# Score operands taken from whole transposes and spread to head rows through DRAM, second query copy on the scalar engine

**Trace summary.** The page is one execution under the profiler, slowest core; times in us unless marked ns, Lnnn a source line. Parts: engine busy times, 40 slices in busy tenths (PEclk is TensorE's granted clock), DMA queues, the critical chain, the costliest instruction groups (busy, mean ns, idle before and its releaser), DMA issues.

```text
span 235.9 us, 6341 instructions
## 1 busy us (share of the span) xinstructions
PE 212.9 (90%) x2411; PEld 141.3 (60%) x2413; DVE 170.9 (72%) x416; ACT 141.5 (60%) x224; POOL 115.4 (49%) x185
## 2 busy tenths in 40 slices
PE   8668799999999999998988999999999698899992
PEld 2235566666676666666665667776666365566651
DVE  6997799999999899998899597633699822333421
ACT  3225799889878798788697683842732262234211
POOL 1674356577766576755212200178745005855540
PEclk9999999999999999999999999999999999999998
DMA  6990000000000000000000000395910049596001
GB/s 193 268 264 12 4 0 7 6 3 3 4 0 3 3 3 4 0 4 4 3 3 0 3 3 0 89 232 139 232 35 0 0 97 224 133 227 134 19 26 44
DMA packets 17097, 14.30 MB, mean 61 GB/s; under 512 B 5018, under 2 KB 12781, under 8 KB 17069
## 3 DMA queue, kind: packets, MB, share of 16 engines
q1 hardware_dynamic: 16774, 13.48, 24.3%
q10 hardware_dynamic: 294, 0.44, 0.5%
HBM read 12.73 MB, written 1.18 MB: 59 GB/s over the span
## 4 chain that ended last, share of the span: by engine, by line
PE 48%; DVE 31%; issue 7%; DMA 5%; ACT 4%; SPq 1%; POOL 1%; DVEq 0%; ACTq 0%; POOLq 0%
DVE negmax L631 14%; PE bank_av L1408 5%; PE bank_st L1408 4%; PE bank_av L1235 4%; DMA cb<-combine_scratch 3%; PE bank_s L1167 3%; PE bank_t L1385 3%; PE bank_t L1180 3%; PE bank_t L1387 2%; PE bank_t L1386 2%; PE bank_t L1208 2%; PE bank_s L1385 2%; PE bank_s L1387 2%; PE bank_s L1386 2%; DVE q2T L624 2%
## 5 line engine op out<-in xcount | busy, mean ns | idle before, releaser
L631 DVE TENSOR_REDUCE negmax<-bank_s 128x6 f32<-128x768 f32 x64 | 60.8, 950 | 5.9 <-PE bank_s L1196 5.1
L1026 ACT ACTIVATE prob<-bank_st 128x768 f32<-128x768 f32 x64 | 52.1, 814 | 11.5 <-PE bank_st L1224 10.1
L557 POOL TENSOR_TENSOR hid<-u,cb 128x512 f32<-128x512 f32 x32 | 40.6, 1282 | 37.4 <-DMA cb<-combine_scratch 19.8
L1020 ACT COPY qkT<-bank_t 128x1024 bf16<-128x1024 bf16 x32 | 32.3, 1008 | 7.1 <-PE bank_t L1180 7.1
L1167 PE MATMUL bank_s<-maskb 64*128 64x128 bf16 x256 | 18.4, 219 | 11.2 <-DVE negmax L631 9.5
L951 DVE SCALAR_TENSOR_TENSOR u<-bank_t,bcol,s 128x512 f32<-128x512 f32 x18 | 13.5, 749 | 20.6 <-ACT s L1110 17.6
L1110 ACT ACTIVATE s<-bank_t,bcol 128x512 f32<-128x512 f32 x18 | 12.4, 687 | 24.7 <-PE bank_t L1387 24.7
L476 POOL TENSOR_SCALAR qcat<-negmax 128x8 bf16<-128x8 f32 x28 | 6.5, 234 | 35.8 <-DVE negmax L638 35.8
L1167 PEld LDWEIGHTS bank_s<-maskb 64*128 64x128 bf16 x256 | 8.3, 94 | 25.4 <-issue 23.0
L1110 ACT ACTIVATE s<-bank_s,bcol 128x512 f32<-128x512 f32 x17 | 11.7, 687 | 18.9 <-PE bank_s L1387 18.8
L951 DVE SCALAR_TENSOR_TENSOR u<-bank_s,bcol,s 128x512 f32<-128x512 f32 x17 | 12.7, 748 | 13.1 <-ACT s L1110 7.5
(11 more groups left out here) (184 smaller groups left out, 528.1 us busy)
## 6 DMA issues: line engine op xcount, KB each, us to landing
cb<-combine_scratch SPq DMA_DIRECT2D x32, 256.0 KB, 5.8
w<-We_in SPq DMA_DIRECT2D x3, 512.0 KB, 3.9
y_out<-w SPq DMA_DIRECT2D x4, 256.0 KB, 4.6
xs<-x_in SPq DMA_DIRECT2D x1, 896.0 KB, 7.0
cs<-ctx_in SPq DMA_DIRECT2D x1, 896.0 KB, 9.7
maskf<-masks_in ACTq DMA_DIRECT2D x1, 320.0 KB, 4.0
w<-ws_in SPq DMA_DIRECT2D x3, 64.0 KB, 3.7
xs<-x_in SPq DMA_DIRECT2D x1, 128.0 KB, 3.0
```

Source lines behind the costliest of these rows:

```text
L557: g.tensor_tensor(hid[:, r % H_BUFS, :], u[:, c % U_BUFS, :], cb[:, part % CB_BUFS, r % CB_STEP, :], ALU.mult).then_inc(hid_done, 1)
L631: v.tensor_reduce(negmax[:, j % 2, 2 * a:2 * a + 2, :], bank_s[:, :, 0:3 * P].rearrange("p h (n s) -> p h n s", s=P), AX_X, ALU.max, negat ...
L1020: s.copy(qkT[:, j, :, :], ps_t).then_inc(qk_ready, 1)
L1026: s.activation(prob[:, j % 2, 2 * a:2 * a + 2, :], bank_st[:, :, 0:3 * P], ACT.Exp).then_inc(exp_done, 1)
```

**Timings so far.**

| what | value |
|---|---|
| time, median of 3 runs | 237.23 us (237.04 to 238.23) |
| time of the profiled execution / its span | 237.65 us / 235.9 us |
| busy in the span: PE, DVE, ACT, POOL | 212.9, 170.9, 141.5, 115.4 us |
| busy in the 20 us from 55 to 75 us: PE, DVE, ACT, POOL | 18.81, 19.10, 17.04, 12.80 us |
| mean share of the 16 DMA engines from 55 to 75 us | 0.01 |
| granted clock of TensorE, 0 to 180 us | 1.00 |
| chain of waits over the span: PE, DVE, issue, DMA, ACT | 48%, 31%, 7%, 5%, 4% |

**Reference program.**

```
q = layernorm(x); k = v = ctx_1024            # 16 heads of 8 channels
scores = einsum('bhtd,bhsd->bhts', qh, kh) / sqrt(8)
attn = softmax(scores + alibi_bias)           # -inf above the diagonal
x = x + tanh(g_xattn) * einsum('bhts,bhsd->bhtd', attn, vh)
x = x + tanh(g_ffn) * ffn(layernorm(x))       # 16 experts, top 2, one shared
```

**Modification.** Batch 0 is built as before. From batch 1 on, `build_k`, `transposed` and `operands` are gone. Query and key tiles are transposed whole in fp32 (four 128x128 transposes a batch), ScalarE copies them from PSUM as fp32 (`wideT`) and as bf16 (the high piece), GpSimd makes the remainder and the two lower pieces in this layout, SyncE writes the pieces to a DRAM tensor in 12 transfers a batch, one for each block of 8 rows of a head, and reads them back in two transfers a batch into `qkT`, which has two buffers now. The rows of positions and slopes of `qkT` are copied once from its buffer 0 to buffer 1. GpSimd still builds `qcat` for the second transposes. `second_q` moves from VectorE to ScalarE. The `u` buffers of the experts' layer lie partly in `prob` and `qkT`.

```diff
-U_BUFS = 13
+U_OWN = 2
+U_BUFS = U_OWN + 4 + 8
+PIECES = 3
+Q_PIECES = (0, 0, 0, 1, 1, 2)
+K_PIECES = (2, 0, 1, 0, 1, 0)
+WRITES = len(Q_PIECES) + len(K_PIECES)
+HIGH_WRITES = (Q_PIECES + K_PIECES).count(0)
 ...
+            def write_rows(b, piece):
+                for which, order in enumerate((Q_PIECES, K_PIECES)):
+                    for c, source in enumerate(order):
+                        if source == piece:
+                            rows = rows_dram[b % 2, c * DH:(c + 1) * DH, :, which, :].rearrange("d h n -> h d n")
+                            sp.dma_start(rows, pieces[:, piece, which, :]).then_inc(
+                                high_rows_out if piece == 0 else rows_out, 16)
+            def read_rows(b):
+                for p in range(2):
+                    source = rows_dram[b % 2, :, p:H:2, :, :].rearrange("r x w n -> r x (w n)")
+                    sp.dma_start(qkT[p * ROWS:p * ROWS + QK, b % 2, :, :, :].rearrange("r j a n -> r (j a) n"),
+                                 source).then_inc(qk_in[b % 2], 16)
+            for b in range(1, B):
+                if b > 2:
+                    sp.wait_ge(qk_in[b % 2], 32 * ((b - 1) // 2))
+                sp.wait_ge(wide_out, 4 * b)
+                write_rows(b, 0)
+                if b == 1:
+                    sp.wait_ge(qk_ready, UPB)
+                    for p in range(2):
+                        fixed = slice(p * ROWS + QK, p * ROWS + K_ST)
+                        sp.dma_start(qkT[fixed, 1, :, :, :], qkT[fixed, 0, :, :, :]).then_inc(fixed_rows, 16)
+                sp.wait_ge(middle_done, b)
+                write_rows(b, 1)
+                sp.wait_ge(low_done, b)
+                write_rows(b, 2)
+                sp.wait_ge(high_rows_out, 16 * HIGH_WRITES * b)
+                sp.wait_ge(rows_out, 16 * (WRITES - HIGH_WRITES) * b)
+                wait(sp, st_done, 2 * UPB * (b - 1))
+                read_rows(b)
 ...
+            def wide_rest(b):
+                pool.wait_ge(wide_out, 4 * b)
+                g.tensor_tensor(wrest[:, :, :], wideT[:, :, :], pieces[:, 0, :, :], ALU.subtract).then_inc(rest_done, 1)
+            def wide_middle(b):
+                pool.wait_ge(rest_done, b)
+                wait(pool, rows_out, 16 * (WRITES - HIGH_WRITES) * (b - 1))
+                g.tensor_scalar(pieces[:, 1, :, :], wrest[:, :, :], 1.0, 1.0, ALU.mult, ALU.mult).then_inc(middle_done, 1)
+            def wide_low(b):
+                pool.wait_ge(middle_done, b)
+                g.tensor_tensor(pieces[:, 2, :, :], wrest[:, :, :], pieces[:, 1, :, :], ALU.subtract).then_inc(low_done, 1)
 ...
+                    if j == 0 and b == 0:
+                        wide_rest(1)
+                    if j == 0 and exists(b + 1):
+                        wide_middle(b + 1)
+                        wide_low(b + 1)
+                    if j == 0 and exists(b + 2):
+                        power(b + 2)
                     if j in (1, 2) and exists(b + 1):
                         build_q(b + 1, 1 - odd, j - 1)
                     if j == 3 and exists(b + 2):
-                        build_k(b + 2, odd, 0)
-                        power(b + 2)
+                        wide_rest(b + 2)
 ...
-            def second_q(b, j):
-                n = UPB * b + j
-                dve.wait_ge(t2_done, n + 1)
-                if j == 0:
-                    wait(dve, xt_done, b - 2)
-                if j == 1:
-                    wait(dve, logit_done, min(b - 2, EARLY_LOGITS))
-                wait(dve, st_done, 2 * n - 2)
-                v.tensor_copy(q2T[:, j % 2, :, :], ps_t2).then_inc(q2_ready, 1)
 ...
+            def second_q(b, j):
+                n = UPB * b + j
+                act.wait_ge(t2_done, n + 1)
+                if j == 0:
+                    wait(act, xt_done, b - 2)
+                if j == 1:
+                    wait(act, logit_done, min(b - 2, EARLY_LOGITS))
+                wait(act, st_done, 2 * n - 2)
+                s.copy(q2T[:, j % 2, :, :], ps_t2).then_inc(q2_ready, 1)
 ...
+            def wide_copies(b, which):
+                act.wait_ge(wide_done, 4 * (b - 1) + 2 * (2 - which))
+                wait(act, rest_done, b - 1)
+                wait(act, high_rows_out, 16 * HIGH_WRITES * (b - 1))
+                source = ps_wide[min(b, 2) - 1][:, which, :]
+                s.copy(wideT[:, which, :], source).then_inc(wide_out, 1)
+                s.copy(pieces[:, 0, which, :], source).then_inc(wide_out, 1)
 ...
+                    if b == 0 and j == 0:
+                        wide_copies(1, 1)
+                        wide_copies(1, 0)
                     if exists(eb):
                         exponent(eb, ej, 1)
+                    if exists(pb):
+                        second_q(pb, pj)
+                    if exists(b + 2) and j in (2, 3):
+                        wide_copies(b + 2, 3 - j)
 ...
+            def wide_transposed(b, which):
+                source = qhat[:, b % 2, :, :] if which == 0 else cs[:, TPB * b:TPB * (b + 1), :]
+                if which == 0:
+                    pe.wait_ge(qhat_ready, b + 1)
+                else:
+                    pe.wait_ge(cr_in, 16)
+                if b == 1 and which == 1:
+                    pe.wait_ge(tg_ready, 1)
+                if b == 2 and which == 1:
+                    pe.wait_ge(qk_ready, UPB)
+                wait(pe, wide_out, 4 * (b - 1) + 2 * (1 - which))
+                for t in range(TPB):
+                    transpose(ps_wide[min(b, 2) - 1][:, which, t * P:(t + 1) * P], source[:, t, :], ident).then_inc(wide_done, 1)
             def scores(b, j, a):
                 n = UPB * b + j
-                pe.wait_ge(qk_ready, n + 1)
+                if b == 0:
+                    pe.wait_ge(qk_ready, j + 1)
+                else:
+                    pe.wait_ge(qk_in[b % 2], 32 * ((b + 1) // 2))
+                if b == 1:
+                    pe.wait_ge(fixed_rows, 32)
 ...
-                    if exists(b) and exists(nb):
-                        if nb == 1 and nj == 0:
-                            pe.wait_ge(consts_set, 2)
-                        transposed(nb, nj, odd if j < UPB - 1 else 1 - odd)
+                    if b == 0 and j < UPB - 1:
+                        transposed(j + 1)
+                    if b == 0 and j == 0:
+                        wide_transposed(1, 1)
+                        wide_transposed(1, 0)
                     if isinstance(b, int) and b == 0 and j < 3:
                         keep_warm(3)
                     if exists(ob):
 ...
                     if exists(eb):
                         scores_t(eb, ej, 1)
                     if exists(pb):
+                        if pb == 1 and pj == 0:
+                            pe.wait_ge(consts_set, 2)
                         second(pb, pj, odd if j > 0 else 1 - odd)
+                    if exists(b + 2) and j in (2, 3):
+                        wide_transposed(b + 2, 3 - j)
 ...
```

More of the change, by code:

```diff
@@ L189, in program @@
         rstd = sb("rstd", [P, TPB])
-        qhat = sb("qhat", [P, TPB, D])
+        qhat = sb("qhat", [P, 2, TPB, D])
+        wideT = sb("wideT", [P, 2, SEQ])
+        wrest = sb("wrest", [P, 2, SEQ])
+        pieces = sb("pieces", [P, PIECES, 2, SEQ], BF16)
         qrest = sb("qrest", [P, TPB * H, DH])
@@ L193, in program @@
         qcat = sb("qcat", [P, 2, TPB, H, ROWS], BF16)
-        kcat = sb("kcat", [P, 2, TPB, H, ROWS], BF16)
+        kcat = sb("kcat", [P, TPB, H, ROWS], BF16)
         vcat = sb("vcat", [P, 2, TPB, H, QUAD])
-        qkT = sb("qkT", [P, UPB, 2, 2 * SEQ], BF16)
+        qkT_store = sb("qkT", [P, 2 * UPB * TG])
+        qkT = qkT_store[:, :].bitcast(BF16).rearrange("p (f j a n) -> p f j a n", f=2, j=UPB, a=2)
         q2T = sb("q2T", [P, 2, 2, SEQ], BF16)
@@ L240, in program @@
         s1 = sb("s1", [P, SLOTS, TG])
-        u = sb("u", [P, U_BUFS, TG])
+        u_own = sb("u", [P, U_OWN, TG])
+        probs = prob[:, :, :, :].rearrange("p j h n -> p (j h n)")
+        u = ([u_own[:, n, :] for n in range(U_OWN)] + [probs[:, n * TG:(n + 1) * TG] for n in (0, 1, 2, 5)]
+             + [qkT_store[:, n * TG:(n + 1) * TG] for n in range(2 * UPB)])
         hid = sb("hid", [P, H_BUFS, TG])
@@ L252, in program @@
         ps_t = bank_t[:, 0, :].bitcast(BF16).rearrange("p (a n) -> p a n", a=2)
+        ps_wide = [bank[:, 0, :].rearrange("p (w n) -> p w n", w=2) for bank in (bank_ot, bank_t)]
         ps_t2 = bank_t2[:, 0, 0:SEQ].bitcast(BF16).rearrange("p (a n) -> p a n", a=2)
@@ L283, in program @@
         q_step, k_step = sem("q_step"), sem("k_step")
+        wide_done, wide_out = sem("wide_done"), sem("wide_out")
+        rest_done, middle_done, low_done = sem("rest_done"), sem("middle_done"), sem("low_done")
+        high_rows_out, rows_out = sem("high_rows_out"), sem("rows_out")
+        fixed_rows = sem("fixed_rows")
+        qk_in = [sem("qk_in%d" % n) for n in range(2)]
```

(68 more changed lines are left out.)

40 lines of the change are left out of this document (14 added, 26 removed).

**Outcome.** Run time went up by 12.3%.

The changed kernel takes 266.3 us (264.45 to 268.4, 4 runs) against 237.13 us beside it: 12.3% slower, ratio 1.1229 with an interval of 1.114 to 1.132. The profiled execution took 268.08 us, its span is 266.2 us. Two single executions further down (271.05 and 249.93 us) stood over 1.5% above the fastest of their kernel and are left out of the medians given there.

A forecast was written before the change was run, and what follows sets the result against it. The prediction took attention to be bound by its fullest engines, with the experts' stage unchanged. Sum: 237.2 - 8 (shorter units) + 8 (wait before batch 1) + 2 (later batches) = 239 us, range 231 to 247.

The forecast's parts named there:

- A unit of about 3.4 us, 0.3 us less, over 28 units 8 us: Attention stage: with ScalarE then fullest at some 3.15 us, a unit falls from 3.68 to about 3.4 us, saving 8 us.
- ScalarE keeps its load: Attention unit on ScalarE: the 1.01 us copy goes; second query copy, 0.59 us, and wide copies, 0.37 us, replace it.
- Everything stands for about 8 us: Before batch 1's first scores: TensorE, in order, waits for rows through DRAM until 35 to 36 us, adding 8 us.
- May cost 0 to 1.5 us each; I take 2 us in all: Later batches: DRAM write and read take about 13 us, nearly the batch's own 13.6, adding 2 us in all.

**Why the prediction was wrong.**

**The measured cause.** The kernel is 29.2 us slower (266.3 against 237.1) mainly because the score operands come through DRAM by a path of 17.1 us, longer than a batch, and TensorE, in order, stands for it. With all transfers sent but TensorE waiting for none of them the kernel took 246.7 us: 19.6 us are the wait, with the low clock behind it. With the transfers gone too it took 242.9 us (3.8 us), and with the wide transposes, copies and pieces gone as well 236.4 us (6.5 us). That last is 0.9 us under the kernel before beside it, which is all that the work taken out brought. 19.6 + 3.8 + 6.5 - 0.9 = 29.0.

**"A unit of about 3.4 us, 0.3 us less, over 28 units 8 us": this step failed first.** It read the stage as bound by how full the engines are and took the load off them. With the eight transposes, the 1.01 us copy of each unit and the key rows left out and nothing put in their place (all scores read batch 0's operands, the second query copy and VectorE's order are those of the change), the kernel took 236.4 us, 0.9 us less than before, not 8. TensorE was busy for 67.95 of 80 us there against 74.79, VectorE for 66.72 against 74.24, at the same speed. A unit has two row maxima, and the transposes stood between the first and the second. That stretch is a loop of its own: scores into the one bank, the 0.95 us maximum out of it, two hand-overs, 1.49 us in all. Before, it took 1.59 us in the last two units of a batch and 1.50 then, so that 0.1 us was to be had by thinning TensorE. The second reason is that the change moved VectorE's statistics and `qhat` of a later batch into this stretch of the first two units, which got 0.71 us longer a batch and used up the 0.62 us by which the other stretches got shorter. The forecast did not speak of this move, and what the change would have brought without it no run shows. A sign was in the profile before: three engines busy by 85 to 96% (17.04 to 19.10 of 20 us) that hand single buffers round may be bound by the chain and not by the load of the fullest.

**"ScalarE keeps its load": right, and beside the point.** The second query copy took 0.58 us on ScalarE (0.59 was said) and the four wide copies of a batch 0.39 us each, so that the sum of ScalarE's work is as forecast. But the wide work is not spread over the units. It stands round the batch's border, in part ahead of a copy and a shift that TensorE waited for by 0.50 and 0.43 us in the batch looked at. With it the kernel without transfers took 242.9 us, without it 236.4: 6.5 us, a term that the sum lacked.

**"Everything stands for about 8 us" before batch 1: right in mechanism, near in size.** TensorE stands until batch 1's rows are back from DRAM, as was said. The gap before batch 1's first maximum is 12.3 us against 2.4 before, 9.9 us more. The fixed rows went out at 23.9 us (22.4 was said), the lower pieces were issued until 29.4 (26.5), batch 1 started at 39 (35 to 36). The low clock after it, 0.50 from 39.2 to 43 us, was not in the sum.

**"May cost 0 to 1.5 us each; I take 2 us in all" in later batches: mis-sized.** The path was reckoned at 13 us from the lower pieces on, nearly the batch's own time. It is 17.1 us, and begins with all twelve writes: the last wide copy ends with the batch, so the high pieces' six writes stand in the chain too. A write took 0.60 to 0.65 us of SyncE and not 0.5, the reads 7.0 us and not 6. With half of the writes left out from batch 3 on the kernel took 256.6 us, 9.7 less, most of it in the gaps into batches 3 to 7 (18.7 to 12.1 us). These terms together, the wait forecast as 8 + 2 = 10 us, measured 19.6 us with the low clock.

**Not in the forecast: the transfers' presence**, 3.8 us between sent without TensorE waiting and not sent. The traces of the two show no difference from batch 3 to the last maximum (75.66 and 75.68 us, with the DMA engines busy by 0.43 and 0.01), so it is not the traffic there. In the attention stage the difference, 3.0 us, arises in batches 1 and 2, beside waits of GpSimd and ScalarE for sent rows and a low clock of TensorE; their shares stay open.

The direction, slower, was given a chance of 0.55 and came true by the reason named for it, the wait for the rows. But that wait was priced at 10 us, a third of the loss of 29.2 us, and set off against a gain of 8 us that was not there. The second query copy on ScalarE, a suspect after the result, has little part in it: put back on VectorE in the changed kernel it gave 265.2 us (1.1 less, inside the spread of the runs), moved alone in the kernel before 238.3 us (1.1 more).

**What to carry to other kernels.**

Before counting a saving, find which loop the removed work lies in: in a ring of single buffers, take the distance between two uses of the buffer (here scores, maximum, scores: 1.5 us) as the floor of that stretch, and a stretch that stands at 1.59 us can give 0.1 us, however full its engines are. Look also at what moves in the program order with the change: statistics moved ahead of a maximum made two such stretches 0.71 us longer. A trip through DRAM has to be laid against the time from its last input to its first use, with every issue, landing and read in it: here 7.3 us until the twelfth write is begun, 2.0 until it has landed, 0.6 for the first read's issue and 7.0 for the second's landing, against one batch of some 14 us. Small work for a later batch goes behind what others wait for in an engine's program order, not ahead of it; this last is read from the waits in the trace, and no run here moved it.

**What was not expected of the hardware.**

A VectorE instruction ended together with a GpSimd one that had begun before it, at more than five times its usual length. Timeline of the run without transfers (GpSimd's subtraction, then VectorE's 128x4 minimum of two SBUF operands):

```profile
78.18 1.16 POOL L496 TENSOR_TENSOR pieces<-wrest,pieces 128x512 bf16<-128x512 f32 x1
...
78.43 0.93 DVE L658 TENSOR_TENSOR negmax<-negmax 128x4 f32<-128x4 f32 x1
```

The minimum takes 0.17 us as a rule (its median over 32), here 0.93, and ends at 79.36 with GpSimd's 79.34; in the first batch it took 1.12 us (17.60 to 18.72), again beside that line (17.54 to 18.70). The Trainium skill, SBUF — State Buffer, section "SBUF: two separate sides", says that of a GpSimd instruction that reads SBUF and a VectorE instruction with two SBUF inputs the one that starts first has the port pair shared by the two engines for its whole length, and the other is blocked until then; these rows agree. Before the change the same minimum never took over 0.168 us.

SyncE's time to issue one write of 64 KB in 512-byte pieces was 0.60 us, twelve in a row 7.6 to 8.5 us, and the last had landed 2.0 to 3.6 us after its issue began (2.04, 2.59 and 3.62 us in three batches). The Trainium skill, DMA: Bandwidth & Descriptors, section "Anatomy of one DMA", describes GpSimd's queue and puts a fixed cost near 2 us mostly on the confirmation that the last byte has landed; the shortest landing here, 2.04 us on SyncE's queue, agrees with that size, and the issuing of the eleven writes ahead of it took 7.3 us.
